# Sixteen unrolled chunk pipelines of a convolution and expert kernel rewritten as hardware loops

**Trace summary.** How to read it: one execution, slowest core, us unless ns; L and a number is a source line. 1 busy time by engine, 2 the same in 40 slices (tenths; PEclk the granted TensorE clock), 3 DMA queues, 4 the chain that set the end, 5 groups by cost and what they waited for, 6 DMA issues and landing times.

```text
span 950.4 us, 14111 instructions
## 1 busy us (share of the span) xinstructions
PE 839.9 (88%) x4958; PEld 558.4 (59%) x4958; DVE 697.9 (73%) x1577; ACT 606.6 (64%) x926; POOL 276.0 (29%) x294
## 2 busy tenths in 40 slices
PE   5655769999999987999999999999999999999365
PEld 4554638888888875555555555555555555554154
DVE  5997958988888872577777877777778777755453
ACT  5887846733444461687786776877867768766133
POOL 3444046630565562011112121111122221111300
PEclk9886979999999977999999999999999999999765
DMA  6459966401232116223023042231231421000199
GB/s 190 136 172 231 236 167 221 162 1 44 82 120 75 57 53 163 51 85 91 13 87 101 11 146 59 77 98 21 88 109 31 136 70 43 7 1 21 52 382 361
DMA packets 58542, 101.03 MB, mean 106 GB/s; under 512 B 6422, under 2 KB 37194, under 8 KB 58344
## 3 DMA queue, kind: packets, MB, share of 16 engines
q1 hardware_dynamic: 38936, 50.91, 18.1%
q0 software_dynamic: 13664, 38.93, 14.3%
q10 hardware_dynamic: 5872, 10.29, 2.8%
HBM read 51.76 MB, written 53.47 MB: 111 GB/s over the span
## 4 chain that ended last, share of the span: by engine, by line
PE 67%; DVE 8%; DMA 7%; issue 4%; ACT 3%; POOL 2%; SPq 0%; POOLq 0%; ACTq 0%; DVEq 0%
PE banks L1352 24%; PE banks L1369 24%; DMA y_in<-token_y 4%; PE banks L1252 3%; PE banks L1313 3%; DMA slot_rows<-ut,slot 2%; PE banks L1382 2%; PE banks L1336 2%; DVE hi L860 2%; PE banks L1179 2%; POOL slot_rows L482 2%; PE banks L1187 2%; ACT ut L543 2%; PE banks L1305 1%; PE banks L1244 1%
## 5 line engine op out<-in xcount | busy, mean ns | idle before, releaser
L1352 PE MATMUL banks<-x_hl,w_hl 128*128 128x480 f16 x1152 | 264.8, 366 | 0.0
L1369 PE MATMUL banks<-h_hl,w_hl 128*128 128x480 f16 x1152 | 264.2, 366 | 0.5 <-DVE y L1102 0.5
L493 POOL DMA_INDIRECT token_y<-y_rows,number x96 | 107.4, 1119 | 424.0 <-DVE y_rows L1120 405.1
L1093 DVE TENSOR_TENSOR h_hl<-h,h_hl 128x480 f16<-128x480 f32 x192 | 125.7, 655 | 132.8 <-ACT h L647 128.7
L646 ACT ACTIVATE h_hl<-banks,b_here,units 128x480 f16<-128x480 f32 x192 | 144.2, 751 | 122.2 <-PE banks L1352 120.0
L1369 PEld LDWEIGHTS banks<-h_hl,w_hl 128*128 128x128 f16 x1152 | 112.6, 98 | 121.4 <-issue 1.5
L1352 PEld LDWEIGHTS banks<-x_hl,w_hl 128*128 128x128 f16 x1152 | 112.9, 98 | 105.6 <-issue 0.5
L647 ACT ACTIVATE h<-banks,b_here,units 128x480 f32<-128x480 f32 x192 | 142.9, 744 | 0.0
L482 POOL DMA_INDIRECT slot_rows<-ut,slot x72 | 79.5, 1105 | 82.1 <-DVE slot L983 65.7
L1313 PE MATMUL banks<-wv,fc 128*128 128x256 f32 x288 | 73.4, 383 | 0.0
L1179 PE MATMUL banks<-ident,work 128*128 128x128 f32 x288 | 45.2, 309 | 20.9 <-DMA work<-in_x 8.1
(11 more groups left out here) (157 smaller groups left out, 1376.6 us busy)
## 6 DMA issues: line engine op xcount, KB each, us to landing
w_raw<-in_w SPq DMA_DIRECT2D x16, 1024.0 KB, 6.2
slot_rows<-ut POOLq DMA_DIRECT2D x8, 1590.0 KB, 25.3
rows<-slot_rows SPq DMA_DIRECT2D x24, 496.9 KB, 6.9
work<-in_x SPq DMA_DIRECT2D x18, 512.0 KB, 3.8
token_y<-ut POOLq DMA_DIRECT2D x6, 1536.0 KB, 7.2
y_in<-token_y SPq DMA_DIRECT2D x18, 512.0 KB, 12.3
out_dram<-planar ACTq DMA_DIRECT2D x18, 512.0 KB, 6.6
ut<-in_inv SPq DMA_DIRECT2D x18, 96.0 KB, 2.9
```

Source lines behind the costliest of these rows:

```text
L493: pool.indirect_dma_start(out=token_y[:, :], out_offset=bass.IndirectOffsetOnAxis(number[m % PAIR][:, j:j + 1], 0), in_=y_rows[m % 2][:, j ...
L1093: dve.tensor_tensor(part[:, 1, :], h32[f % 2][:, :], part[:, 0, :], ALU.subtract).then_inc(h_lo, 1)
L1352: last = pe.matmul(o, w1_hl[b][:, wp, u, f * P:(f + 1) * P], x_hl[m % 2][:, xp, u, :], start=n == 0, stop=n == 5)
L1369: last = pe.matmul(banks[:, 3 + u, 0:STEP], w2_hl[b][:, wp, f, u * P:(u + 1) * P], part[:, hp, :], start=f == 0 and wp + hp == 0, stop=f = ...
```

**Timings so far.**

| what | value |
|---|---|
| median of 3 runs | 952.06 us |
| the profiled execution's own time | 952.13 us |
| its span in the profile | 950.4 us, 14111 instructions |
| mean granted TensorE clock | 0.935 of full speed |
| PE busy | 839.9 us (88%) |
| DVE busy | 697.9 us (73%) |
| ACT busy | 606.6 us (64%) |
| POOL busy | 276.0 us (29%) |
| instruction fetch (queues q8 and q14) | 70 packets, 0.89 MB |

**Task.**

```python
def _L0_conv_ref(fuse, Wq, bq, Wk, bk, Wv, bv):
    FQ = jnp.broadcast_to(_freq_filter(fuse[0], 'high_pass'), fuse.shape)   # floor(255*(|x|-min)/range), masked FFT, |ifft|
    ...
    fuse_Query = _conv1x1(FQ, Wq, bq).reshape(B, C, H * W)
    ...
    mask_KQ = jax.nn.softmax(mask_KQ, axis=0)       # B is 1, so every entry is 1
    ...
    mask = (mask_KQ @ Fuse_Q_mask).reshape(B, C, H, W)
    fuse_Value = _conv1x1(fuse, Wv, bv)
    return fuse_Value + fuse_Value * mask

x = x + _L0_conv_ref(_ln_c(x), ...)
t = _to_tokens(x)
t = t + _L0_ffn_ref(_ln_t(t), ...)     # top-1 of 8 experts, capacity 1440, relu(x w1 + b1) w2 + b2, times its probability
x = _from_tokens(t, x)
```

**Change tried.** A second helper, `pipeline`, is added, and 16 of the calls of `unrolled` become calls of it. It unrolls the first passes, then runs the rest as a hardware loop (`Fori`), whose body holds `turn` chunks (2, 3 or 6), and unrolls the last drain. Inside the loop k is a register expression: wait values, chunk addresses and the guard of `past` are worked out from it, and each `hold` adds its semaphore increment. A two-chunk loop with lags 0 or 1 unrolls four chunks or fewer and makes 7 or 8 passes. The phase of value and routing keeps `unrolled` on PE, ACT and DVE, as do GpSimd's two other chunk lists and the experts.

```diff
+def pipeline(eng, n, turn, stages):
+    longest = max(lag for lag, _ in stages)
+    head = -(-(longest + 2) // turn)
+
+    def fixed(s):
+        for lag, stage in stages:
+            k = s - lag
+            if 0 <= k < n:
+                stage(k, k % turn, lambda d, k=k: k // d)
+
+    for s in range(head * turn):
+        fixed(s)
+    with eng.Fori(head, n // turn) as i:
+        for q in range(turn):
+            for lag, stage in stages:
+                stage(i * turn + (q - lag), (q - lag) % turn,
+                      lambda d, q=q, lag=lag: i * (turn // d) + (q - lag) // d)
+    for s in range(n, n + longest):
+        fixed(s)
...
-            unrolled(NCH, 2, [(0, load_x)])
+            pipeline(sp, NCH, 2, [(0, load_x)])
-            unrolled(NCH, 2, [(0, load_basis)])
+            pipeline(sp, NCH, 2, [(0, load_basis)])
-            unrolled(NCH, 6, [(0, load_y)])
+            pipeline(sp, NCH, 6, [(0, load_y)])
-            unrolled(NCH, 6, [(5, scatter)])
+            pipeline(pool, NCH, 6, [(5, scatter)])
-            unrolled(NCH, 2, [(0, keep_x), (1, x_deviation), (2, keep_f), (1, x_normalised)])
+            pipeline(act, NCH, 2, [(0, keep_x), (1, x_deviation), (2, keep_f), (1, x_normalised)])
-            unrolled(NCH, 2, [(0, magnitude), (1, scale_half)])
+            pipeline(act, NCH, 2, [(0, magnitude), (1, scale_half)])
-            unrolled(NCH, 2, [(0, square), (1, root)])
+            pipeline(act, NCH, 2, [(0, square), (1, root)])
-            unrolled(NCH, 3, [(0, keep_sum), (0, store)])
+            pipeline(act, NCH, 3, [(0, keep_sum), (0, store)])
-            unrolled(NCH, 2, [(1, split_biases), (1, x_sums), (3, greatest), (1, x_gather), (3, smallest),
+            pipeline(dve, NCH, 2, [(1, split_biases), (1, x_sums), (3, greatest), (1, x_gather), (3, smallest),
                                    (1, x_inverse)])
-            unrolled(NCH, 2, [(0, scale_f), (1, levels)])
+            pipeline(dve, NCH, 2, [(0, scale_f), (1, levels)])
-            unrolled(NCH, 2, [(0, split_root), (1, query_max)])
+            pipeline(dve, NCH, 2, [(0, split_root), (1, query_max)])
-            unrolled(NCH, 6, [(0, add_y)])
+            pipeline(dve, NCH, 6, [(0, add_y)])
-            unrolled(NCH, 2, [(0, turn_x), (2, turn_f)])
+            pipeline(pe, NCH, 2, [(0, turn_x), (2, turn_f)])
-            unrolled(NCH, 2, [(0, turn_q), (1, sums)])
+            pipeline(pe, NCH, 2, [(0, turn_q), (1, sums)])
-            unrolled(NCH, 2, [(0, wave), (3, query)])
+            pipeline(pe, NCH, 2, [(0, wave), (3, query)])
-            unrolled(NCH, 3, [(0, turn_sum)])
+            pipeline(pe, NCH, 3, [(0, turn_sum)])
```

**Outcome.** The kernel now needs 0.53% more time.

The changed kernel takes 956.29 us (median of 4 runs, 955.69 to 956.76) against 951.23 us (4 runs): ratio 1.0053, 95% interval 1.0039 to 1.0067, about 5 us slower. Measured again beside the kernel before, in a second series, it took 956.63 us (8 runs) against 953.03 us (19 runs): 1.0037 (1.0022 to 1.0051), 3.6 us slower. So it is slower by 3.6 to 5 us, not by the 17 us forecast.

What follows compares the result with a forecast made beforehand. It took VectorE to pace the first stage, ScalarE and VectorE to be busy in the second, TensorE and VectorE nearly full in the third, DMA to hold the last; 952 + 17 (14.4 and 2.4) = 969, predicted 968 us, range 952 to 992.

Steps and rivals of the forecast that it cites:

- the 17 us forecast: Whole kernel: 14.4 us of register work plus 2.4 us of back edges, added to 952 us to give 969 us.
- no arithmetic goes away, and that what is added is sequencer work: Four changed stages: no arithmetic or transfer removed; back edges, register sums for waits and addresses, and semaphore increments added.
- 0.3 us a chunk wherever an engine has no slack, 14.4 us for three stages: First three stages: register work estimated at 0.3 us a chunk, 8% of 3.88 us; 48 x 0.3 = 14.4 us.
- the count of 48 chunks: First three stages: about 16 chunks of each run in a loop, 48 in all, each charged 0.3 us.
- no row has a price for register work: Profile before the change: no row was said to price register work, so 0.3 us a chunk was estimated.
- an engine without slack feels all the added work: First three stages, TensorE's 76.03 of 80 us in the third included: 0.3 us a chunk, part already hidden by queued instructions.
- back edges are cheap, about 0.1 us: First three stages: a tenth of a microsecond for each back edge, 24 x 0.1 = 2.4 us.
- the last stage is held by transfers and gets nothing: Last stage, the final sum: DMA holds the pace at a share of 0.98, so no added time.
- fewer fetches give nothing back: Second stage, DMA saturated (1.03): fewer instructions to fetch, but ScalarE works nearly back to back, so no visible gain.

**Why the forecast had the direction right and the size wrong.**

**The main cause.** The kernel got 3.6 to 5 us slower, and about 2.5 us of that (good to about 1 us) is two of the sixteen loops: ScalarE's in the second stage (absolute values and levels) and VectorE's in the first (statistics and reductions). With just these two lists written out again the kernel took 954.17 us where the changed one took 956.63 and the kernel before 953.03, and the stretches of the two stages became 2.33 us shorter. What costs there is work of the sequencer that stands behind a wait or a branch and ahead of the engine's next operation. Of the rest, about a microsecond, the loops of the final sum are the probable cause, not a shown one.

**That no arithmetic goes away, and that what is added is sequencer work: right.** The counts of arithmetic stayed, a thousand instructions were added, and the direction was as forecast. The first two stages are 1.24 and 1.44 us longer; the third, which was charged like them, is not.

**0.3 us a chunk wherever an engine has no slack, 14.4 us for three stages: the step that failed.** The term was mis-sized by a factor of five or more. In the first stage six of VectorE's steps grew by 0.14 to 0.24 us, five of them right behind a back edge, and the stretch grew by 1.24 us in all. In the second ScalarE paid about 0.1 us a chunk (1.96 instead of 1.86 us), 1.44 in all. In the third nothing that shows. A smaller part of the error is the count of 48 chunks: the loops of VectorE in the first stage, ScalarE in the second and TensorE in the third hold 12, 14 and 12, together 38. The forecast also held that no row has a price for register work. That was an oversight: the trace of the kernel before has one, in the view of the one loop that was there already, by its line.

```profile
L1388 PEldq ALU_OP  x18: 36/36/42, 359.3 to 372.6; - x18
L1388 PEldq COMPARE_BRANCH  x18: 76/208/228, 359.4 to 372.7; - x18
```

With 36 ns for a sum, 0.3 us a chunk would have meant eight of them, all in the open. The changed kernel's trace shows 35 to 45 ns for a register sum in the loops of ScalarE and VectorE, about 55 for the fused one that works out the magnitude's address on ScalarE, 17 to 21 for an increment, 40 to 63 for a compare-and-branch on ScalarE and VectorE, and 76 to 213 on TensorE in the first stage. Many of them run while the engine is busy with operations of 0.8 to 1.4 us.

**That an engine without slack feels all the added work: half right.** TensorE's 76 of 80 us in the third stage were charged with it. But four lists as loops in that stage alone left the kernel at 952.05 us beside 953.37. That fits a sequencer that works ahead of its engine. In the second stage it can't: ScalarE's magnitude waits for the operation just ahead of it on the same engine. Behind that wait the sequencer still has an increment of 17 ns and, since the address depends on the loop's register, a register operation of 55 ns, and the magnitude starts after them. With a constant address in the same loop the pace was 1.88 us: 0.08 of the 0.11 us by which the magnitude was late is the address.

**That back edges are cheap, about 0.1 us: right in size on VectorE, too much on ScalarE.** From the start of VectorE's last operation of a pass to the start of the first of the next it was 0.19 to 0.22 us instead of 0.08 to 0.09, 0.6 us in the five edges. ScalarE in the second stage took 1.96 us for a chunk whether a back edge lay before it or not. VectorE's steps inside a pass mostly stayed at 3.88 to 3.90 us, so in the first stage the loss came with the edge and with the register work queued up behind it. Passes of six chunks, with one edge where there had been five, didn't win it back (66.89 us for the stretch against 67.02, and 65.78 before the change), since other steps grew, so it isn't shown that the branch by itself is what costs there. The Trainium skill (Advanced Engine Details and Errata, Control Flow Timing) gives about 51 ns for an unconditional branch and 108 ns for a compare-and-branch. By this trace the latter is 45 ns in the median on ScalarE, 56 on VectorE and 207 on TensorE, so here the measurement decides.

**That the last stage is held by transfers and gets nothing: probably a microsecond short.** In the trace of the changed kernel it took 53.6 us instead of 52.6, and with its four lists written out 52.7; the whole kernel then took 954.37 us beside 953.37. Each store is issued about 0.2 us later after its copy, but two traces with these late stores show no longer stretch (52.7 and 52.8 us), so the cause stays open.

**That fewer fetches give nothing back: right as far as seen.** The instruction queues moved 61 packets, before 70, and no stretch got shorter. The Trainium skill (Runtime: NRT & Kernel Launch, Instruction fetch mechanics) says that a taken branch whose target is outside the current window of two pages forces a fetch of the target page before execution goes on. No run here shows such a stall at these short loops; the longest time from the start of VectorE's last operation of a pass to the start of the next pass's first was 0.36 us.

**What to carry to other kernels.**

How full an engine is doesn't tell what a hardware loop will cost it: TensorE, busy 76 of 80 us in the third stage, paid nothing that shows. Look instead for an operation whose wait ends last, and ask what the sequencer has still to do after it. On ScalarE the dynamic address was then the costliest part, 0.08 of 0.11 us a chunk, since the register operation that works it out stood behind the wait. Where code size matters, roll up every list but those few: here two of sixteen held about two thirds of the price.

**What was not expected of the hardware.**

TensorE's compare-and-branch took 207 ns in the median in the first stage, over four times that of ScalarE (45 ns), and loops on TensorE cost nothing that the third stage shows. The kernel before scattered by 6 us over the 31 runs of one series (948.95 to 955.31), more than the change itself. So a loss of 1.5 us was readable only as the length of a stretch, which in the second stage repeats to a tenth of a microsecond (34.16 to 34.23 us from the first to the last magnitude, in the five traces with that loop unchanged). Not every stretch does: the query products took 75.7 to 76.7 us in the traces with their loops.
